# Cross-attention and quantised FFN on one core: transposes of the first five slots' attention outputs one step later

## The edit

The transposed outputs of slots 0 to 4 stand in step n+2 instead of n+1 on TensorE and ScalarE, behind the queries of that step on TensorE and behind the second half of the exponentials on ScalarE. VectorE already had the low part in step n+2; there it moves from in front of the queries' low part to behind it. Slots 5 to 31 stay as they were, so step 6 holds the transposes of slots 4 and 5.

```diff
+LATE = 5
@@
+        def late(n):
+            return 0 <= n < LATE
@@ ScalarE, step(g)
                 if live(g + 1):
                     exps(g + 1, 1)
+                if late(g - 2):
+                    transposed_outputs(g - 2)
                 if live(g + 3):
                     keys_values(g + 3)
-                if live(g - 1):
+                if live(g - 1) and not late(g - 1):
                     transposed_outputs(g - 1)
@@ VectorE, step(g)
                 if live(g - 1):
                     divide(g - 1)
-                if live(g - 2) and g != NSLOT - 1:
+                if live(g - 2) and g != NSLOT - 1 and not late(g - 2):
                     transposed_outputs(g - 2)
                 if live(g + 2) and g != NSLOT - 3:
                     queries(g + 2)
+                if late(g - 2):
+                    transposed_outputs(g - 2)
                 for m in outs(g):
                     add_out(m)
@@ TensorE, step(g)
                 if live(g + 2):
                     queries(g + 2)
+                if late(g - 2):
+                    transposed_outputs(g - 2)
                 if g == -2:
                     output_bias()
                 if live(g - 1):
@@
-                if live(g - 1) and g != NSLOT - 3:
+                if live(g - 1) and g != NSLOT - 3 and not late(g - 1):
                     transposed_outputs(g - 1)
```

## What the kernel has to compute

```python
def _L0_xattn_ref(q, k, v, Wq, bq, Wk, bk, Wv, bv, Wo, bo):     # H = 16, D = 64
    qh = (q @ Wq + bq).reshape(b, n_q, H, D)
    kh = (k @ Wk + bk).reshape(b, n_k, H, D)
    vh = (v @ Wv + bv).reshape(b, n_k, H, D)
    scores = jnp.einsum('bnhd,bmhd->bhnm', qh, kh)
    scores = jnp.where(causal, -jnp.inf, scores)
    att = jax.nn.softmax(scores / np.sqrt(D).astype(np.float32), axis=-1)
    att_out = jnp.einsum('bhnm,bmhd->bnhd', att, vh).reshape(b, n_q, H * D)
    return att_out @ Wo + bo

x = x + _L0_xattn_ref(_layernorm(x), ctx_1024, ctx_1024, ...)
x = x + _L0_ffn_ref(_layernorm(x), ...)      # gate, up, silu, down, with fake quantisation of activations and weights
```

## The kernel as it stood

| what | value |
|---|---|
| time, median of 3 runs | 274.82 us (273.87 to 276.11) |
| the profiled execution, its own time | 273.76 us |
| its span in the trace | 272.0 us |
| TensorE matmul busy | 250.8 us (92%) |
| VectorE busy | 225.8 us (83%) |
| GpSimd busy | 204.1 us (75%) |
| ScalarE busy | 190.4 us (70%) |
| granted TensorE clock | 0.999 |

### Profiler output for the unedited kernel

The page is one execution under the profiler, slowest core; times in us unless marked ns, Lnnn a source line. Parts: engine busy times, 40 slices in busy tenths (PEclk is TensorE's granted clock), DMA queues, the critical chain, the costliest instruction groups (busy, mean ns, idle before and its releaser), DMA issues.

```text
span 272.0 us, 8011 instructions
## 1 busy us (share of the span) xinstructions
PE 250.8 (92%) x3062; PEld 184.8 (68%) x3064; DVE 225.8 (83%) x459; ACT 190.4 (70%) x516; POOL 204.1 (75%) x248
## 2 busy tenths in 40 slices
PE   5788997799999999999999999999997999898893
PEld 5455765587788888877888888778876734343462
DVE  4778899798989988888898899798795873899895
ACT  2678999668788776877768767888872316875580
POOL 5699999986897989997968688996657017856093
PEclk9999999999999999999999999999999999999999
DMA  7984899998989885597766544659596001200035
GB/s 210 339 262 83 113 172 178 158 130 161 200 131 182 125 200 131 85 187 144 117 110 81 80 80 78 93 112 149 108 127 119 18 2 31 49 0 2 0 116 193
DMA packets 95591, 33.03 MB, mean 121 GB/s; under 512 B 84585, under 2 KB 95298, under 8 KB 95554
## 3 DMA queue, kind: packets, MB, share of 16 engines
q1 hardware_dynamic: 95500, 32.52, 63.0%
q10 hardware_dynamic: 54, 0.01, 0.0%
HBM read 9.58 MB, written 2.10 MB: 43 GB/s over the span
## 4 chain that ended last, share of the span: by engine, by line
PE 62%; POOL 17%; DVE 6%; DMA 5%; ACT 4%; issue 3%; SPq 1%; POOLq 0%; DVEq 0%; ACTq 0%
PE high L1163 24%; PE low L1163 11%; PE pv L1163 7%; PE low L1230 5%; POOL prob L581 4%; PE low L1290 4%; PE low L1458 4%; DMA probT<-prob 3%; POOL prob L578 3%; DMA Wq_stage<-in_L_xattn_Wq 2%; POOL h L637 2%; PE low L1218 2%; PE low L1440 2%; POOL xh L508 1%; DVE peaks L1106 1%
## 5 line engine op out<-in xcount | busy, mean ns | idle before, releaser
L581 POOL TENSOR_TENSOR prob<-prob 128x480 f16<-128x480 f32 x63 | 69.4, 1101 | 5.2
L687 ACT ACTIVATE prob<-low,exp_bias 128x120 f32<-128x120 f32 x256 | 71.2, 361 | 2.1
L578 POOL TENSOR_SCALAR prob<-prob 128x480 f16<-128x480 f32 x63 | 39.1, 621 | 21.2 <-ACT prob L687 20.3
L886 DVE TENSOR_REDUCE low<-low 128x4 f32<-128x480 f32 x64 | 39.2, 658 | 10.4 <-PE low L1230 10.1
L1163 PE MATMUL high<-xT,Wq_hi 128*128 128x512 f16 x128 | 38.4, 382 | 0.6 <-DVE Wq_lo L860 0.5
L1163 PE MATMUL pv<-v_hi,probT 120*128 120x65 f16 x512 | 29.2, 193 | 2.4 <-DMA probT<-prob 2.3
L1163 PEld LDWEIGHTS pv<-v_hi,probT 120*128 120x128 f16 x512 | 26.8, 97 | 6.3 <-DMA probT<-prob 2.8
L708 ACT ACTIVATE k_hi<-high,bk_sb 128x240 f16<-128x240 f32 x32 | 14.8, 463 | 21.1 <-PE high L1163 21.1
L1163 PE MATMUL low<-Wo_hi,oT_hi 128*128 128x256 f16 x108 | 29.5, 273 | 0.0
L1163 PE MATMUL low<-Wo_hi,oT_lo 128*128 128x256 f16 x108 | 29.4, 272 | 0.0
L1163 PE MATMUL low<-Wo_lo,oT_hi 128*128 128x256 f16 x108 | 29.4, 272 | 0.0
(11 more groups left out here) (200 smaller groups left out, 710.9 us busy)
## 6 DMA issues: line engine op xcount, KB each, us to landing
x_sb<-in_x SPq DMA_DIRECT2D x4, 512.0 KB, 4.5
out<-y SPq DMA_DIRECT2D x8, 256.0 KB, 2.1
Wk_stage<-in_L_xattn_Wk SPq DMA_DIRECT2D x4, 256.0 KB, 6.1
Wv_stage<-in_L_xattn_Wv SPq DMA_DIRECT2D x4, 256.0 KB, 6.3
Wq_stage<-in_L_xattn_Wq SPq DMA_DIRECT2D x4, 256.0 KB, 7.6
Wo_f<-in_L_xattn_Wo SPq DMA_DIRECT2D x1, 1024.0 KB, 9.5
probT<-prob SPq DMA_TRANSPOSE x64, 3.2
ctx_sb<-in_ctx SPq DMA_DIRECT2D x4, 240.0 KB, 3.3
```

Source lines behind the costliest of these rows:

```text
L578: nc.gpsimd.tensor_scalar(prob16[:, ring, hd, 0, :, 0:SK], prob[:, ring, hd], 1.0, 0.0, ALU.mult, ALU.add).then_inc(split_hi[hd], 1)
L581: nc.gpsimd.tensor_tensor(prob16[:, ring, hd, 1, :, 0:SK], prob[:, ring, hd], prob16[:, ring, hd, 0, :, 0:SK], ALU.subtract).then_inc(spli ...
L687: last = nc.scalar.activation(prob[:, ring, hd, u], S_bank[hd][:, u * SK:(u + 1) * SK], ACT.Exp, bias=exp_bias[:, ring, hd, u:u + 1], scal ...
L886: nc.vector.tensor_reduce(S_bank[hd][:, 4 * SK:4 * SK + 4], S_bank[hd][:, 0:4 * SK].rearrange("p (u k) -> p u k", u=4), X, ALU.max).then_i ...
```

## A guess before measuring

TensorE was taken to bound the kernel from about 54 us, with GpSimd and a transfer binding before that; 274.82 - 0.6 gave 274.2 us, range 272.5 to 275.5.

## Timing with the edit

Slower: a run takes 0.83% more time than it did.

The changed kernel took 276.70 us (median of 15 runs, 275.63 to 278.31), the kernel before beside it 274.43 us. The ratio is 1.0083, 95% interval 1.0066 to 1.0101: 2.3 us slower. The profiled execution has a span of 273.8 us against 272.0 us, at a granted clock of 0.997 against 0.999, so TensorE's clock is no part of the difference between the two profiles. (The profiled execution of the changed kernel took 275.63 us, the fastest of its 15, so the spans lie 1.8 us apart and the medians 2.3.) Busy times are nearly the same (TensorE 251.1 after 250.8 us, VectorE 225.8 in both, ScalarE 190.4 in both): the added time is waiting.

The account below looks back on a forecast made before the run.

Parts of the forecast that it names:

- the path of the early steps: Slots before 51.66 us: GpSimd's splits, ending at 46.59 us, and a 5.01 us transfer bind; TensorE's waits there are off it.
- the wait for the transfer: TensorE at 51.66 us: 1.1 us, hanging on GpSimd, where whatever TensorE gains in earlier slots is lost again.
- The saving of 0.6 us: After 51.66 us: queries' low part ends at 53.98 us, not 54.55, so scores start near 54.0 us instead of 54.67 us.
- The 0.63 us left out of the sum: Step transposing both slots 4 and 5: longer only by the 0.63 us of four transposes left out before.
- The way to the other side: Slot 5's transposes wait up to 0.74 us for slot 4's low part; with later transfers held up too, about 275.6 us.

## Review

### Why the prediction was wrong

**The main cause.** The change puts ScalarE's high part of a slot's output behind the second half of the exponentials of the very step in which VectorE wants it. VectorE therefore stands still for up to 1.0 us in front of the low part, 3.4 us in all from 28 to 62 us, and what stands behind it, weight splits and the row maxima of the next slot, comes late. Late row maxima make the next exponentials late, and those make the next high part late: a ring through VectorE and ScalarE. With nothing but ScalarE's high part moved in front of the second exponentials, the kernel took 274.07 us instead of 276.70 us (kernel before: 274.33 and 274.43 us beside them). With the change spread over twelve slots it took 279.07 us, and 274.13 us with that one move added. These runs show the cause. TensorE keeps its late transposes in both kernels with the move, so their place there is not what costs.

Where the time goes: from the scores of slot 3 to those of slot 7, with which step 6 begins, the changed kernel takes 24.33 us against 24.11 us before, although its waits for the outputs' low part and the transfer are gone there; TensorE waits 1.31 us for the values' low part and 1.48 us for a weight's instead, both of which VectorE delivers late. With ScalarE's part ahead the same stretch takes 22.48 us. Step 6 takes 7.86 us against 6.05 us: 1.19 us of waiting for slot 4's low part, of which VectorE stood 0.99 us waiting for the high part, and 0.63 us for the second set of transposes. With five late slots the ring, at 6.11 us a turn on average, is hardly longer than TensorE's full step of about 6.05 us (scores at 54.61 and 60.66 us before the change). With twelve it goes on at 6.46 us a turn from 67.63 to 106.40 us, and the 0.41 us over TensorE's step agree with the cost of 4.7 / 12 = 0.39 us for each late slot.

VectorE working through its list in order is what lets one blocked low part hold up work that is ready: with the low part of slots 0 to 3 put behind the ready weight work, ScalarE left as in the change, the kernel took 274.01 us. The Trainium skill, "Trainium Architecture — The Big Picture", section "Inside one NeuronCore", says that every engine has a stream of instructions of its own and that the engines meet only at semaphores. The trace agrees: the low part starts 0.03 us after the high part it waited for (55.04 and 55.07 us), and the weight work behind it not before.

**The step that failed.** The prediction said that nothing changes for the path of the early steps: GpSimd's splits and the transfer bind there, and TensorE enters the path at 51.66 us either way. It looked at TensorE's and VectorE's lists and not at ScalarE's. Before the change the high part of slot 3 was done at 47.98 + 0.69 = 48.67 us, as this row of its timeline has it, and VectorE used it at 53.15 us: 4.5 us of slack, which is why no wait for it was in the trace. The change spends all of it: the high part ends at 54.33 + 0.71 = 55.04 us, the low part starts at 55.07 us.

```profile
47.98 0.69 ACT L728 ACTIVATE oT_hi<-low,bv_sb 128x512 f16<-128x512 f32 x1 [0.43 <-PE low L1290]
```

So the path did change: the chain of waits leaves GpSimd at 31.96 us, and GpSimd itself waits 1.06 us for exponentials at 52.76 us, a step sooner than its first such wait of before (57.70 us). The prediction also said that what TensorE gains in the early slots it loses again at the wait for the transfer, 1.1 us before the change. That wait is gone in the changed kernel. With VectorE's low part behind the weight work it is 0.3 us, and scores 7 come at 53.05 us instead of 54.61 us.

**The saving of 0.6 us.** The prediction expected the queries' low part at 53.98 us instead of 54.55 us, as it changes places with the outputs' low part. The places did change, but it ended at 53.99 + 0.74 = 54.73 us, because the division in front of it was itself 0.84 us later (reciprocal at 53.14 instead of 52.30 us): the ring had taken more than the swap gave, and scores 7 began at 54.79 us against 54.61 us before. The mechanism was not empty. With ScalarE's part ahead scores 7 came at 53.62 us, 1.0 us sooner than before. But the second set of transposes in step 6 takes most or all of such a gain back: the time was 274.07 us beside 274.33 us. No run parts how much of the gain is the swap.

**The 0.63 us left out of the sum.** The prediction mentioned that step 6 holds a second set of transposes and did not add it. In the timeline it is there, as 0.63 of the 1.99 us by which scores 8 are late. On its own terms the sum should have come to about zero (0.6 - 0.63), 274.8 us. It was a slip of bookkeeping, not the main cause: with ScalarE's part ahead, or with VectorE's low part behind the weight work, the same extra set is there and the time is no longer than before.

**The way to the other side.** The prediction named the right place, slot 5's transposes waiting for slot 4's low part, at up to 0.74 us and 275.6 us in all. The wait was 1.19 us, since VectorE had itself stood 0.99 us in front of that low part for want of the high part, and the time was 276.70 us. It was listed as a risk of one pass of VectorE, when the wait in front of that pass was what mattered. The range ended at 275.5 us, below every one of the 15 measured runs.

### What to carry to other kernels

When an instruction is moved on several engines at once, walk each engine's list for the step and ask of every hand-over how long the data had lain ready before: slack that no wait shows is the first thing such a move spends. An instruction whose data are ready when its turn comes does not hold up the list behind it; one that has to wait must stand behind the work that is ready and that others wait for. Two engines that hand to each other twice in one step form a ring, and its period has to be summed over all steps that it will run through, with the extra work that some of them hold, and compared with the step of the bottleneck engine. Here it was 6.11 against 6.05 us over the first five slots, and the loss of 0.8% came from the waits that the late low parts left TensorE with. Over the later slots of twelve it was 6.46 us, and the loss 1.5%.

### What was not expected

A stage in which TensorE is 8.00 us busy in each 8 us has little room around it, and its busy time hardly shows when it is held up. With twelve late slots the scores at 93.41 and 100.20 us lie 6.79 us apart instead of 6.04 us, yet the stretch from 92 to 100 us still reads 7.77 us busy. The starts of the same instruction from step to step tell what the busy share hides. In that stretch VectorE is busy for 6.89 us and ScalarE for 5.44 us of 8: neither was short of time, they waited for each other.
